# Weights of the second expert loaded after the second gather, and eight row buffers for five, in a mixture-of-experts stage

## What was changed

The number of row buffers `XR` goes from 5 to 8, so that GpSimd issues seven gathers before its loop in place of four, and a gather waits for the add eight tiles back in place of five. The wait of SyncE for the gather of tile 1 moves from ahead of expert 2's weights to ahead of expert 1's.

```diff
@@ expert_stage
-    XR, YR = 5, 3
+    XR, YR = 8, 3
@@ block.sync, loop over the experts
-                if e == 2:
+                if e == 1:
                     sp.wait_ge(x_gathered[1], 16)
                 need(sp, w_loaded, 32 * e)
                 for i in range(2):
                     sp.dma_start(halves(e, i)..., parts[...]...).then_inc(w_loaded, 16)
```

## The program it belongs to

```python
logits = xt @ Wg.T
scores = jax.nn.softmax(logits, axis=-1)
w, idx = jax.lax.top_k(scores, 2)
w = w / (w.sum(axis=-1, keepdims=True) + 1e-20)
cw = jnp.zeros((T, E)).at[jnp.arange(T)[:, None], idx].add(w)
h = silu(einsum('td,ehd->teh', xt, W1)) * einsum('td,ehd->teh', xt, W3)   # E=8, H=704, D=256
out = einsum('teh,edh->ted', h, W2)
y = einsum('te,ted->td', cw, out)                                         # added to the residual h
```

## The kernel as it stood

| | |
|---|---|
| median of 3 runs | 1811.96 us (1805.84 to 1815.75) |
| the profiled execution, its time | 1804.35 us |
| its span in the profile | 1802.5 us |
| TensorE busy, share of the span | 1544.0 us, 86% |
| VectorE busy | 1190.3 us, 66% |
| ScalarE busy | 860.2 us, 48% |
| GpSimd busy | 781.2 us, 43% |
| mean granted TensorE clock | 0.947 |

### Its profile

How to read it: one execution, slowest core, us unless ns; L and a number is a source line. 1 busy time by engine, 2 the same in 40 slices (tenths; PEclk the granted TensorE clock), 3 DMA queues, 4 the chain that set the end, 5 groups by cost and what they waited for, 6 DMA issues and landing times. The chain is left out here.

```text
span 1802.5 us, 25577 instructions
## 1 busy us (share of the span) xinstructions
PE 1544.0 (86%) x8253; PEld 1205.1 (67%) x8253; DVE 1190.3 (66%) x2174; ACT 860.2 (48%) x1428; POOL 781.2 (43%) x638
## 2 busy tenths in 40 slices
PE   5899999997787697688777898777999977999997
PEld 3677777775466575576666753256777647888886
DVE  4798888986698998998999550044545333444443
ACT  4555555541489769779876132112312221333332
POOL 7566676765255755765776120000001142234432
PEclk9999999999988899898999999889999988999998
DMA  5434434341100000000000629902950018775222
GB/s 183 179 130 154 156 145 186 114 151 50 38 1 1 1 1 1 1 1 1 1 1 2 246 94 397 421 22 43 289 153 16 30 61 312 254 234 144 45 39 27
DMA packets 60167, 194.92 MB, mean 108 GB/s; under 512 B 9568, under 2 KB 37600, under 8 KB 43008
## 3 DMA queue, kind: packets, MB, share of 16 engines
q1 hardware_dynamic: 50256, 176.83, 26.5%
q0 software_dynamic: 9792, 16.60, 4.4%
HBM read 128.22 MB, written 65.18 MB: 107 GB/s over the span
## 5 line engine op out<-in xcount | busy, mean ns | idle before, releaser
L1043 DVE TENSOR_TENSOR_SCAN s_hs<-s_dA,bank 128x512 f32<-128x512 f32 x256 | 301.9, 1206 | 14.9 <-PE bank L733 6.5
L722 PE MATMUL bank<-ident,s_w 128*128 128x128 f32 x1024 | 172.0, 295 | 48.1 <-DVE s_hs L1043 34.1
L733 PE MATMUL bank<-ident,s_hs 128*128 128x128 f32 x1024 | 170.5, 294 | 47.1 <-DVE s_hs L1043 28.0
L1173 POOL TENSOR_TENSOR s_w<-s_dtxT,s_bc 128x512 f32<-128x512 f32 x128 | 133.0, 1040 | 151.5 <-PE bank L722 148.0
L733 PEld LDWEIGHTS bank<-ident,s_hs 128*128 128x128 f32 x1024 | 129.4, 151 | 80.2 <-DVE s_hs L1043 45.1
L39 PE MATMUL bank<-xT,w_in_high 128*128 128x512 f32 x512 | 171.2, 405 | 12.4 <-DVE xT L369 7.0
L881 ACT ACTIVATE s_dA<-s_dt,s_neg_a 128x512 f32<-128x512 f32 x256 | 172.9, 712 | 9.4 <-DVE s_hs L1043 9.3
L722 PEld LDWEIGHTS bank<-ident,s_w 128*128 128x128 f32 x1024 | 127.4, 152 | 70.7 <-DVE s_hs L1043 41.2
L39 PE MATMUL bank<-s_w,s_xT 128*128 x702 | 167.7, 383 | 2.6 <-DVE s_hh L2514 1.5
L1182 POOL TENSOR_TENSOR s_y<-s_y,s_part 128x512 f32<-128x512 f32 x118 | 151.9, 1288 | 29.8 <-ACT s_part L893 29.4
L413 DVE SCALAR_TENSOR_TENSOR acc<-bank,taps,acc 128x511 f32<-128x511 f32 (+2 forms) x192 | 142.9, 747 | 25.8 <-ACT acc L320 21.2
(11 more groups left out here) (378 smaller groups left out, 3206.1 us busy)
## 6 DMA issues: line engine op xcount, KB each, us to landing
s_w<-expert_parts SPq DMA_DIRECT2D x16, 2176.0 KB, 11.7
s_W<-in_s_W SPq DMA_DIRECT2D x32, 1024.0 KB, 17.2
expert_rows<-s_pad SPq DMA_DIRECT2D x8, 2193.0 KB, 22.4
expert_low<-in_s_w SPq DMA_DIRECT2D x16, 1088.0 KB, 5.0
expert_parts<-expert_high SPq DMA_DIRECT2D x16, 1088.0 KB, 4.2
expert_parts<-expert_low SPq DMA_DIRECT2D x16, 1088.0 KB, 4.0
s_Wg<-in_s_Wg SPq DMA_DIRECT2D x16, 1024.0 KB, 18.7
w_in<-in_W_inT SPq DMA_DIRECT2D x4, 1024.0 KB, 7.0
```

What stands on the lines that cost most here:

```text
L722: mm = pe.transpose(input_bank(g, c)[:, t * P:(t + 1) * P], w[:, g % 2, t, c * P:(c + 1) * P], ident[:, :])
L733: mm = pe.transpose(state_bank(g, t)[:, c * P:(c + 1) * P], hs[:, g % 2, c, t * P:(t + 1) * P], ident[:, :])
L1043: dve.tensor_tensor_scan(hs[:, g % 2, c, :], dA[:, (g * MI + c) % AHEAD, :], input_bank(g, c)[:, :], 0.0, ALU.mult, ALU.add).then_inc(hs_r ...
L1173: pool.tensor_tensor(w[:, g % 2, t, :], dtxT[:, b % 2, t, :], bc[:, b % 2, t, g % S:g % S + 1].broadcast_to([P, INNER]), ALU.mult).then_in ...
```

## Forecast, written ahead of the run

The prediction took TensorE to bound the expert stage, so only its start and few stops could be shortened. Savings of 3.7 + 2 + 0.6 = 6.3 us gave about 1806 us, eight times in ten within 1799 to 1814.

## Timing with the edit

The edit saved 0.5% of the run time.

| | before | after |
|---|---|---|
| median of 10 runs each | 1808.84 us | 1801.03 us |
| lowest and highest | 1805.64 to 1818.79 us | 1798.18 to 1807.97 us |
| ratio, with its 95% interval | | 0.995 (0.9932 to 0.9969) |
| the profiled execution, its time | 1804.35 us | 1802.24 us |
| span | 1802.5 us | 1800.4 us |

The kernel became faster by 0.50% (0.31% to 0.68%), some 9 us. The two profiled executions lie only 2.1 us apart, and neither may stand for its kernel: the profiled execution of the kernel before was faster than each of the ten timed ones, that of the kernel after was slower than six of ten. (Over all 91 timed runs of the kernel before, the later ones of the experiments included, 25 were faster than 1804.35 us.) So the pair of traces shows what changed, and the timed runs show how much.

What follows compares the result with a forecast made beforehand.

Steps and rivals of the forecast that it cites:

- the middle class: Whole kernel: the time changes by no more than 0.5% either way, chance 0.77.
- the idle time at the start: Start of the expert stage: TensorE's 3.74 us wait for the first gather goes, 3.7 us saved.
- the clock: First tile's 18 matmuls, 6.08 us at granted clock 0.67: without the idle time, 2 us come back.
- the buffers: Mid-stage: eight row buffers remove TensorE's one gather wait of 0.33 us, 0.6 us with what follows.
- The scatter: Start of the expert stage: without expert 1's load, the last scatter lands in some 3 us, over 4 us sooner.
- The way to a slower kernel: Early tiles: loads slow gathers; a late one for tile 2 or 3 stops TensorE some 10 us: 1821 us.

## Afterwards

### Why the prediction was right, and where its sum was wrong

The prediction gave 1806 us within 1799 to 1814, and no change beyond 0.5% as the likeliest case. Measured were 1801.03 us and a ratio of 0.995 (0.9932 to 0.9969). The range held the time; the gain, about 9 us by the ratio, is larger than the 6.3 us of the sum and lies on the very edge of the middle class. Of the 5 us between forecast and time, 3.1 us are the starting point: the sum was taken from the median of three runs, 1811.96 us, and that of ten is 1808.84 us. Its three terms were 3.7 us for the idle time at the start, 2 us for the clock and 0.6 us for the buffers. The first came, the second was too large and the third far too small, and the two errors partly made up for each other; that the sum came near is in that part luck.

The main cause of the outcome is that small transfers in a chain no longer wait beside weight loads where that stops TensorE. It acts in two places. One is the start of the stage, where the change loads expert 1's weights only behind the second gather and so takes the load away from the last scatter and the first gathers: 4.5 us in the trace. In timed runs of one set the kernel with eight buffers alone took 1802.75 us and the one with the wait moved as well 1797.74 us (that one had four result buffers in place of three, which bought nothing that could be measured). The other is mid-stage, where eight row buffers let TensorE run on while a load holds the adds up: 0.27% with the buffers alone, 4.9 us, interval 1.3 to 8.3 us. The two look about equal, but the intervals leave room for one to be twice the other.

**The scatter.** The prediction said that the last scatter of rows would land in some 3 us in place of 7.88, with expert 1's weights out of its way, and that 3.7 us of idle time of TensorE would go. It landed in 2.44 us and the idle time went. With expert 1's weights released right behind the last scatter, ahead of the gathers, the gather took 6.72 us in place of 2.72, TensorE stood idle 2.36 us, and the ratio went back to 0.9977. So this step was right. The Trainium skill, page "DMA: Bandwidth & Descriptors", section "Queues, rings and completion order", says that each DMA engine takes turns between its queue rows and changes rows only at the end of a packet. By that rule a small transfer beside a load is slowed but needn't wait for the whole load; the trace agrees: that gather landed at 1525.25 while the load's traffic still ran at 406 GB/s in 1530 to 1532.

**The clock.** The prediction counted 2 us for the first tile's 18 matmuls, on the ground that the granted clock falls because TensorE stood idle. This term was mis-sized, and its reason was too simple: they took 6.06 us before and 5.48 us after, 0.6 us less. TensorE still has gaps of 1.0 and 1.4 us between the two turned tiles and the first product, and the granted clock was 0.72 over these matmuls. It stood at its lower level, 0.50 (1.2 GHz), from about 1521.5 to 1528 before and still from about 1521 to 1524 after. In other kernels without the long idle time they took 4.11 us (granted clock 1.00, the wait moved and six buffers), 5.66 us (0.70, the wait moved and five buffers) and 6.93 us (0.55, the whole change and four result buffers), with the same gaps. In those that kept an idle time of 2.4 to 4.1 us they took 5.44 to 6.58 us. The two ranges overlap: what the clock gives there varies from one execution to the next, and the idle time ahead of it does not decide it alone. As they take 4.11 us at the full clock, 2 us is what would be gained if nothing were lost. The Trainium skill, page "TensorE: Matmul & The Clock Gate", section "Part 1: The HAM clock gate (the "warmup" mystery)", says that the point at which the clock rises varies from run to run, as the window of activity that is watched runs free of the kernel. The executions agree with a varying point, though none can show the window.

**The buffers.** The prediction counted 0.6 us for eight row buffers, from the one wait for a gather of 0.33 us that the trace had. This is the term that was wrong: it took one execution's wait for that of all. With the buffers alone the kernel gained 4.9 us (1.3 to 8.3), and with only 16 columns of the weights of experts 4 to 7 loaded in each transfer, five buffers did about as well (ratio 0.998). In both the long times vanish: none of 23 runs over 1810 us, where 28 of 91 runs of the kernel before are. Room for eight buffers of which five are used gives 1.0005. The profiled execution of the kernel before took 1804.35 us, less than any of the ten timed ones of the first comparison (1805.64 to 1818.79 us) and less than 66 of all 91. That the long runs are those with late gathers in mid-stage is argued from these figures; no trace of one with the wait in its old place was taken. With the wait moved and five buffers the stops were seen, 2.43 and 5.76 us.

**The way to a slower kernel.** The prediction named it: the loads of experts 1 to 3 run behind the first adds, a gather of tile 2 or 3 comes late, TensorE stops and loses clock. It priced it at 1821 us. The mechanism is real, but not for tiles 2 and 3, whose gathers wait for no add. With the wait moved and five buffers, two of the first adds met these loads where one did before, and the gather of tile 6 came late (2.43 us). The longer stop, 5.76 us at tile 14, came with later loads that held up two more adds. That kernel was slower, 1.0022 (1.0001 to 1.0044), some 4 us, with 13 us more between the first and the last weighting in its trace. The eight buffers absorb this: from there to the whole change the ratio falls by 0.7%, some 13 us. So the gains don't add up part by part: the buffers give about 5 us with the wait in its old place and about 13 us with it moved; the moved wait gives about 4 us with eight buffers and loses about 4 us with five.

**What took the place of the wait.** With eight row buffers the next limit is the three result buffers: VectorE waited 13.6 us in all for landed adds, and TensorE lost 0.7 us by it. With four of them those waits went, and the ratio stayed, 0.9952 against 0.995.

### What to carry to other kernels

A transfer that is pulled out of a busy stretch goes to another stretch: ask which small transfers it meets there, and by how much their chain may fall back before the compute engine stops. Where a serial chain of small DMAs is only a little quicker than the compute per tile (5.4 against 6.7 us here), it makes up a delay slowly. So two adds held up shortly after each other add up (at 1595 and 1607 in the kernel with the wait moved and five buffers), and the stop shows some tiles behind the first of them (at 1616 there); more buffers are the price of that. And where a kernel's times spread by 1%, read the profiled execution's own time first: if it is one of the faster ones, a wait that looks small in it may be several microseconds in others.

### What the runs showed of the hardware that was not expected

- The same 18 matmuls took from 4.11 to 6.93 us in profiled executions that all had no idle time ahead of the first turned tile and the same gaps of 1.0 and 1.4 us behind it, with granted clocks from 1.00 to 0.55 over them.
- An indirect scatter or gather of 128 rows lands in 2.4 to 2.8 us with no load beside it (2.44 and 2.72 us in the kernel after). Beside a weight load at some 400 GB/s the last scatter took 7.70 to 8.22 us and the first gather 6.72 us. An add took 3.8 us alone and 9.0 to 10.6 us beside a load.
- With the wait moved and six buffers, the twelve times fall into two groups with 5 us between them. The profiled execution, of the slower group, has a stop of 5.93 us; no trace of the faster group was taken.
